# Slice stage of a graph-attention and slice-attention kernel: inverse root by Newton's iteration on GpSimd in place of ScalarE's square root

## The chip, the cores and the metric

One core of one Trainium2 chip. The metric is the device time of one execution in microseconds (us).

## The reference, cut to what matters

The input x has 8192 rows of 256. A graph attention over a sparse 8192x8192 adjacency matrix is added to x; then comes a second layer norm, whose output feeds a slice attention with 8 heads of 64 slices each:

```python
x = x + gnn(layernorm(x), adj, ...)
xn = (x - mean(x)) / sqrt(var(x) + 1e-5)
sw = softmax((xn @ W_x.T + b_x per head @ W_slice.T + b_slice) / temp)   # 64 slices per head
st = einsum(fx, sw) / (sw.sum(rows) + 1e-5)      # then a small scan over slices, and back
```

Only the layer norm of the second line is touched by the change, and in it the term 1 / sqrt(var + eps).

## The kernel before

The kernel runs stages one after the other. The one in question, the slice stage, walks over 66 places: 64 tiles of 128 rows and two extra tiles ("exceptions", e = 0 and 1) for rows which the graph stage could not finish and which are computed anew beside the loop. One pass of the loop is called a turn here, numbered i from 0 to 65. Each engine runs its own program, written out by hand for all turns, and the engines meet only at semaphores. Every engine takes its program strictly in order.

In turn i
- ScalarE (`exponentials`, `copy_weights`, `copy_rows`, `normalise`): eight exponentials of tile i, the copy of the transposed weights of tile i-1 out of PSUM into `sw_t`, the copy of transposed rows i+3, and the normalisation of tile i+4, which needs `rstd` and `less` (minus mean times rstd) of its group. In every eighth turn (2, 10, ..., 50) `norm.root` (L226) stands between the copy and the normalisation. It takes the square roots of the next group of eight tiles at once, on 128x8. Square root and exponential live in different tables of ScalarE, and a table load stands ahead of each when it follows the other.
- VectorE (`shift`, `weights`, `look_ahead`, `extras`): adds the bias and finds the minimum of tile i (L1288, L1289), makes the weights `sw` of tile i-1 (L1296, L1301), gathers the statistics of the group ahead, and does the steps of the exceptions (L1208 to L1234). `look_ahead(i + 3)` finishes the variance in turns 1, 9, ..., 49 (L221, L222) and inverts the root two turns later (L231, L235, L237).
- TensorE: logits of tile i+2 (L1406), transposes of tile i+3 (L1399), transposes and sums of tile i-1 (L1415, L1418), and for an exception four matmuls per turn in six turns (L1429; turns 31 to 36 and 49 to 54).
- GpSimd: adds `sw` of tile i to `slice_sum` (L1501), then the `extras` of turn i+1: in eight turns of each exception (18 to 25 and 36 to 43) three indirect gathers of neighbour rows (L1480), in six turns a scaling (L1130, turns 29 to 34 and 47 to 52), and once, after turn 39, a reduction of a flag over partitions (L1508).
- SyncE stores `sw_t` to DRAM (L1520). ScalarE waits for the store of two tiles before, as `sw_t` has two buffers.

The gathered rows are needed by VectorE in turns 28 and 46 (L1231):

```python
elif r == X_SOFT + 1:
    dve.wait_ge(xnear_in, 16 * KX * (e + 1))
    soft_step(v.tensor_tensor(xz[:], xnear[:, :, C:ROW], xs[:], ALU.add))
```

Of the kernel before, what the change touches and what calls it, by code (L numbers as in the profile page):

```python
# [14 lines left out]
P = 128  # L15
# [17 lines left out]
TQ = 8  # L33
# [25 lines left out]
PRE_BLOCKS = 5  # L59
APART = 5  # L60
EPS = 1e-5
BIG = 2.0 ** 100


# [12 lines left out]
ALU = mybir.AluOpType  # L77
ACT = mybir.ActivationFunctionType
F32 = mybir.dt.float32
U32 = mybir.dt.uint32  # L80
# [20 lines left out]
class Chain:  # L101
# [16 lines left out]
    def step(self, ins):  # L118
        self.n += 1
        return ins.then_inc(self.sem, 1)  # L120
# [40 lines left out]
def build(nc, t):  # L161
    N = t["x"].shape[0]
    NT = N // P
    XQ = NT // TQ
# [7 lines left out]
    with ExitStack() as ctx:  # L172
        def sb(name, shape, dt=F32, c=ctx):
            return c.enter_context(nc.sbuf_tensor(name, shape, dt))

        def sem(name):
            return ctx.enter_context(nc.semaphore(name))
# [12 lines left out]
        root_var = sb("root_var", [P, 2, TQ])  # L190
        mean = sb("mean", [P, NT + TQ])
        rstd = sb("rstd", [P, NT + TQ])
        less = sb("less", [P, NT + TQ])

        class Norm:


            def __init__(self, name, x, negated=False):
                self.x, self.negated = x, negated
                self.gate, self.collected, self.aggregated = pace, sem(f"{name}_collected"), sem(f"{name}_aggregated")  # L200
                self.var_done, self.std_done = sem(f"{name}_var"), sem(f"{name}_std")
                self.inverted, self.rstd_done = sem(f"{name}_inverted"), sem(f"{name}_rstd")

            def collect(self, dve, q, j):

# [11 lines left out]
            def add_eps(self, dve, q, n=TQ):  # L217
# [3 lines left out]
                nc.vector.tensor_copy(mean[:, ds(q * TQ, TQ)], moments[:, :, 0])  # L221
                nc.vector.tensor_scalar(root_var[:, 0, :], moments[:, :, 1], EPS, None, ALU.add).then_inc(self.var_done, 1)  # L222

# [15 lines left out]
            def turn(self, dve, q, j):  # L239
# [9 lines left out]
                if j == TQ // 2 + 1:  # L249
                    self.invert(dve, q)  # L250

            def turn_early(self, dve, q, j):

                if j <= TQ // 2:
                    self.turn(dve, q, j)
                if j == TQ // 2 + 2:
                    self.invert(dve, q)

            def first(self, dve):

# [39 lines left out]
        with ExitStack() as c1:  # L300
# [31 lines left out]
            norm = Norm("first", x_sb)  # L332
# [207 lines left out]
        with ExitStack() as c2:  # L540
# [41 lines left out]
            with ExitStack() as c7:  # L582
# [10 lines left out]
                negated, merged_raw, packed_scaled = sem("negated"), sem("merged_raw"), sem("packed_scaled")  # L593
# [464 lines left out]
        with ExitStack() as c4:  # L1058
# [14 lines left out]
            norm = Norm("second", x_sb, True)  # L1073
# [66 lines left out]
            with nc.Block() as block:  # L1140
                @block.vector
                def _(dve):
# [106 lines left out]
                    def statistics(e, r):  # L1249

                        at = slice(NT + e, NT + e + 1)
                        if r == X_STAT:
# [4 lines left out]
                            v.tensor_copy(mean[:, at], xmoments[:, 0:1])  # L1257
                            v.tensor_scalar(xroot[:, 0:1], xmoments[:, 1:2], EPS, None, ALU.add).then_inc(xvar_done, 1)
                        elif r == X_STAT + 2:
# [69 lines left out]
                @block.scalar  # L1329
                def _(act):  # L1330
                    def normalise(i):
                        tile = tile_at[i]
                        wait(act, t1_done, i - 7)
                        if tile < NT:
                            act.wait_ge(norm.rstd_done, tile // TQ + 1)
                        else:
                            act.wait_ge(xnegated, tile - NT + 1)
                        nc.scalar.activation(xn[:, i % 8, :], x_sb[:, tile, :], ACT.Identity, bias=less[:, tile:tile + 1],
                                             scale=rstd[:, tile:tile + 1]).then_inc(xn_done, 1)

                    def copy_rows(i):
                        act.wait_ge(xt_done, i + 1)
                        wait(act, logit_done, i - 3)
                        nc.scalar.copy(xn_t[:, i % 4, :], p_t[:]).then_inc(xt_copied, 1)

                    def exponentials(i):
                        u = i % 2
                        wait(act, sw_done, i - 1)
                        act.wait_ge(shifted, i + 1)
                        for h in range(H):  # L1350
                            at = slice(h * G, (h + 1) * G)
                            ins = nc.scalar.activation(ex[:, u, at], logit[:, u, at], ACT.Exp, bias=top[:, u, NEG_MAX, h:h + 1],  # L1352
                                                       scale=-1.0, accum_out=top[:, u, SUM, h:h + 1])
                        ins.then_inc(ex_done, 1)

                    def copy_weights(i):
                        u = i % 2
                        wait(act, swt_stored[u], (i // 2) * 16)
                        act.wait_ge(swt_done, i + 1)
                        nc.scalar.copy(sw_t[:, u, :], p_s[u][:]).then_inc(swt_copied, 1)  # L1360

                    def extras(i):
                        for e, r in extra(i, X_SOFT + 1):
                            if r == 0:
                                act.wait_ge(xsoft, e * XS + XT)
                                wait(act, xscaled, e * XG)
                                nc.scalar.activation(xw[:], xz[:], ACT.Exp).then_inc(xexped, 1)
                        for e, r in extra(i, X_STAT + 1):
                            if r == 0:
                                act.wait_ge(xvar_done, e + 1)  # L1370
                                nc.scalar.activation(xroot[:, 1:2], xroot[:, 0:1], ACT.Sqrt).then_inc(xroot_done, 1)

                    norm.root(act, 0)
                    for i in range(4):
                        normalise(i)
                    for i in range(3):
                        copy_rows(i)
                    for i in range(PLACES):
                        exponentials(i)
                        if i > 0:  # L1380
                            copy_weights(i - 1)
                        if i + 3 < PLACES:
                            copy_rows(i + 3)
                        if i % TQ == 2 and i // TQ + 1 < XQ:
                            norm.root(act, i // TQ + 1)
                        if i + 4 < PLACES:
                            normalise(i + 4)
                        extras(i)
                    copy_weights(PLACES - 1)
                    act.wait_ge(t1_done, PLACES)  # L1390
                    nc.scalar.copy(t1[:, 1, :], p_1[1][:]).then_inc(t1_copied, 1)
# [58 lines left out]
                def _(pool):  # L1450
# [34 lines left out]
                    def extras(tile):  # L1485
                        for e, r in extra(tile, 0):
                            if r == X_LIST and e + 1 < EXC:
                                fetch(e + 1)
                            if X_PICK <= r < X_PICK + KX // 3:
                                gather(e, range(3 * (r - X_PICK), 3 * (r - X_PICK) + 3))  # L1490
                            if X_SCALE <= r < X_SCALE + XG:
                                pool.wait_ge(xnormed, e + 1)
                                xscale(nc.gpsimd, r - X_SCALE).then_inc(xscaled, 1)

                    def add(tile):
                        pool.wait_ge(sw_done, tile + 1)
                        if tile == 0:
                            nc.gpsimd.tensor_copy(slice_sum[:], sw[:, 0, :]).then_inc(sum_done, 1)
                        else:
                            pool.wait_ge(sum_done, tile)  # L1500
                            nc.gpsimd.tensor_tensor(slice_sum[:], slice_sum[:], sw[:, tile % 4, :], ALU.add).then_inc(sum_done, 1)  # L1501
                    fetch(0)
                    for i in range(PLACES):
                        add(i)
                        extras(i + 1)
                        if i == X_FLAG + 1:
                            pool.wait_ge(flag_max, 1)
                            nc.gpsimd.partition_all_reduce(over_flag[:], over_flag[:], P, bass.bass_isa.ReduceOp.max).then_inc(flag_all, 1)  # L1508
# [31 lines left out]
        with nc.If(flag > 0):  # L1540
# [132 lines left out]
          with ExitStack() as c9:  # L1673
# [23 lines left out]
            with nc.Block() as block:  # L1697
# [16 lines left out]
                def _(dve):  # L1714
# [6 lines left out]
                    def tile(i):  # L1721
# [3 lines left out]
                        step(v.bn_aggr(moments[:, 0, :], stat6[:, 0, :]))  # L1725
                        step(v.tensor_scalar(root_var[:, 0, 0:1], moments[:, 0, 1:2], EPS, None, ALU.add))
                        hold(dve, aa, i * AA + 1)
# [58 lines left out]
        with ExitStack() as c5:  # L1786
# [22 lines left out]
            with nc.Block() as block:  # L1809
# [114 lines left out]
                def _(dve):  # L1924
# [91 lines left out]
                    step(v.scalar_tensor_tensor(sq[:], y_sb[:], 1.0, y_sb[:], ALU.mult, ALU.mult, accum_out=ms[:, 0:1]))  # L2016
                    step(v.tensor_scalar(ms[:, 1:2], ms[:, 0:1], 1.0 / S, EPS, ALU.mult, ALU.add))
                    assert step.n == NV_MS, step.n
# [150 lines left out]
```

## Time and profile before

| | |
|---|---|
| median of 3 runs | 1850.45 us (1841.69 to 1850.93) |
| the profiled execution, its own time | 1847.81 us |
| its span | 1846.0 us |
| busy over the span: TensorE, VectorE, ScalarE, GpSimd | 88%, 79%, 70%, 61% |
| mean granted clock of TensorE | 0.957 |
| slice stage | about 1289 to 1650 us |

The shares are averages over stages of different kind. A timeline row has the start in us from the span's beginning, the duration, the engine, the line of the code, the operation with output and input, and in brackets the engine's idle time before it and what ended it.

### The profile page before, as it was taken

The page shows a single profiled execution, that of the slowest core. Times are in us where ns is not written, and L with a number is a line of the kernel's source. Part 1 is how long each engine was busy: PE and PEld are TensorE (multiplying, and loading weights), DVE is VectorE, ACT ScalarE, POOL GpSimd, SP SyncE. Part 2 cuts the span into 40 slices and gives each one's busy share as a digit, 9 for nine tenths or more (in the row PEclk, how much of TensorE's full clock was granted, in tenths as well). Part 3 has the DMA queues.
Part 4 walks back from the last instruction along what each step waited for, and adds up shares of the span by engine and source line. Part 5 has one row for each costly group of instructions (what it writes and reads, how often), then busy time and mean ns, then how long its engine had stood idle before and what let it go on. Part 6 is the DMA issues. An engine that isn't in the chain of part 4 may idle for free. (4 is left out here: it accounts for less than half of the span.)

```text
span 1846.0 us, 24236 instructions
## 1 busy us (share of the span) xinstructions
PE 1621.9 (88%) x5826; PEld 1003.1 (54%) x5826; DVE 1466.0 (79%) x4233; ACT 1300.2 (70%) x1893; POOL 1127.7 (61%) x983
## 2 busy tenths in 40 slices
PE   7997799999999999999999999973888987966998
PEld 6784355555555555555555555552444543535777
DVE  5663799999999999999999999987698865436222
ACT  2335988898889888898889888830898776851000
POOL 2333777777788888887777777874338546320720
PEclk9998999999999999999999999986999998986899
DMA  7576989999899999999999999932335231140576
GB/s 185 189 249 241 354 332 346 352 342 339 335 359 347 342 341 348 352 349 337 342 351 347 336 335 353 350 105 84 133 119 186 69 100 45 46 172 1 155 208 178
DMA packets 150168, 463.91 MB, mean 251 GB/s; under 512 B 33546, under 2 KB 103455, under 8 KB 141605
## 3 DMA queue, kind: packets, MB, share of 16 engines
q1 hardware_dynamic: 105808, 369.47, 52.8%
q0 software_dynamic: 33792, 83.86, 15.1%
q10 hardware_dynamic: 10448, 9.26, 1.5%
q8 instruction: 42, 0.69, 0.2%
q14 instruction: 78, 0.63, 0.1%
HBM read 428.97 MB, written 51.65 MB: 260 GB/s over the span
## 5 line engine op out<-in xcount | busy, mean ns | idle before, releaser
L765 POOL DMA_INDIRECT near<-node_table,column x576 | 733.1, 1273 | 212.7 <-issue 160.2
L736 ACT ACTIVATE seen<-adj 128x5120 bf16<-128x5120 f32 (+1 forms) x128 | 462.0, 3609 | 2.0
L731 ACT ACTIVATE seen<-adj 128x8192 bf16<-128x8192 f32 x64 | 450.0, 7031 | 16.4 <-PEq L346 10.3
L658 PE MATMUL p_f<-adj,fold_diag 128*128 128x512 f32 x768 | 390.7, 617 | 12.4 <-PEq L346 10.1
L658 PE MATMUL p_f<-half,fold_diag 128*128 128x512 f32 x640 | 299.9, 600 | 0.0
L678 PE MATMUL p_o<-near,ident 128*128 128x256 f32 x1280 | 293.9, 386 | 3.1 <-DVE near L580 3.1
L678 PEld LDWEIGHTS p_o<-near,ident 128*128 128x128 f32 x1280 | 247.9, 194 | 64.4 <-issue 32.2
L1352 ACT ACTIVATE ex<-logit,top 128x64 f32<-128x64 f32 x528 | 175.7, 338 | 16.7 <-DVE top L1289 16.5
L580 DVE TENSOR_TENSOR near<-near,w 128x1280 f32<-128x1280 f32 x128 | 185.1, 1488 | 2.2
L658 PEld LDWEIGHTS p_f<-half,fold_diag 128*128 128x128 f32 x640 | 117.5, 191 | 125.0 <-issue 125.0
L1501 POOL TENSOR_TENSOR slice_sum<-slice_sum,sw 128x512 f32<-128x512 f32 x65 | 82.8, 1273 | 163.0 <-DVE sw L1301 155.5
L813 DVE SCALAR_TENSOR_TENSOR half<-adj 128x2560 f32<-128x2560 f32 x64 | 181.2, 2830 | 0.0
L1406 PE MATMUL p_l<-wct,b_xn_t 128*128 128x512 f32 x264 | 136.4, 643 | 44.3 <-DVE top L1289 23.0
L658 PEld LDWEIGHTS p_f<-adj,fold_diag 128*128 128x128 f32 x768 | 130.8, 193 | 71.9 <-issue 64.8
L1418 PE MATMUL p<-sw,b_xn 128*128 128x512 f32 x264 | 126.3, 601 | 0.0
L2060 PE MATMUL p_y<-z_out,big 128*128 128x256 f32 x528 | 119.0, 383 | 6.5 <-DVE ob L2074 4.8
L742 ACT ACTIVATE w<-z 128x136 f32<-128x136 f32 x64 | 20.2, 316 | 141.3 <-DVE z L933 141.3
L2060 PEld LDWEIGHTS p_y<-z_out,big 128*128 128x128 f32 x528 | 98.2, 190 | 27.6 <-DVE ob L2074 11.5
L1406 PEld LDWEIGHTS p_l<-wct,b_xn_t 128*128 128x128 f32 x264 | 51.2, 202 | 112.0 <-issue 69.4
L537 POOL TENSOR_TENSOR x_sb<-x_sb,br 128x256 f32 x64 | 46.6, 727 | 100.3 <-DVE xn L267 100.2
L796 DVE MAX8 leaders<-p_f 128x8 f32<-128x256 f32 x256 | 90.6, 416 | 15.6 <-PE p_f L658 15.6
L2074 DVE TENSOR_TENSOR ob<-x,p_y 128x256 f32<-128x256 f32 x64 | 26.4, 420 | 94.7 <-DMA out<-ob 56.3
(323 smaller groups left out, 2598.9 us busy)
## 6 DMA issues: line engine op xcount, KB each, us to landing
adj<-in_adj SPq DMA_DIRECT2D x64, 4096.0 KB
slice_weights_t<-sw_t SPq DMA_DIRECT2D x66, 256.0 KB, 2.0
big<-slice_weights_t SPq DMA_DIRECT2D x66, 256.0 KB, 3.1
near<-node_table,column POOLq DMA_INDIRECT x576
node_table<-row_out SPq DMA_DIRECT2D x64, 132.0 KB, 3.4
resid<-residual_rows SPq DMA_DIRECT2D x64, 132.0 KB, 3.2
near<-node_table SPq DMA_DIRECT2D x64, 132.0 KB, 14.4
x_rows<-resid SPq DMA_DIRECT2D x64, 128.0 KB, 2.6
```

The costliest lines, as they stand in the source:

```text
L580: return eng.tensor_tensor(rows, rows, weight.unsqueeze(3).broadcast_to([P, n, H, D]), ALU.mult)
L658: mm = pe.matmul(p_f[u][:, side * SPAN:(side + 1) * SPAN], fold_diag[:, g * P:(g + 1) * P], src[:, block * SPAN:(block + 1) * SPAN], start ...
L678: mm = pe.matmul(p_o[u][:], by, near[:, n + k, 0:C], start=k == 0, stop=k == SLOTS - 1)
L731: nc.scalar.activation(seen[:], adj[:, u, :], ACT.Sign, accum_out=count[:, tile:tile + 1]).then_inc(counted, 1)
L736: nc.scalar.activation(seen[:, at], adj[:, tile % 2, at], ACT.Abs, accum_out=totals[:, part, tile:tile + 1]).then_inc(counted, 1)
L765: pool.indirect_dma_start(out=near[:, tile % NEARS * SLOTS + k, :], out_offset=None, in_=node_table, in_offset=bass.IndirectOffsetOnAxis(a ...
L796: ins = v.max(leaders[:, 0, 8 * c:8 * c + 8], p_f[u][:, c * QW:(c + 1) * QW])
L813: ins = v.scalar_tensor_tensor(half[:, u, :], adj[:, u, 0:width], 2.0 ** (16 * APART), adj[:, u, far:far + width], ALU.mult, ALU.max)
L1352: ins = nc.scalar.activation(ex[:, u, at], logit[:, u, at], ACT.Exp, bias=top[:, u, NEG_MAX, h:h + 1], scale=-1.0, accum_out=top[:, u, SUM ...
L1406: mm = pe.matmul(p_l[tile % 2][:], xn_t[:, tile % 4, b * P:(b + 1) * P], wct[:, b, :], start=b == 0, stop=b == 1)
L1418: mm = pe.matmul(p_1[b][:], xn[:, tile % 8, b * P:(b + 1) * P], sw[:, tile % 4, :], start=tile == 0, stop=tile == PLACES - 1)
L2060: mm = pe.matmul(p_y[u % 2][:], wt[:, u, q * P:(q + 1) * P], z_out[:, q, :], start=q == 0, stop=q == 3)
```

## The change

For the second layer norm alone, and for all groups but the first, the chain square root (ScalarE), reciprocal, product and copy (VectorE) is replaced. VectorE makes a first guess from the bits of the variance with two operations, in the turn in which the variance is ready (`guess`, called from `turn_early`). GpSimd refines it with four passes of Newton's iteration and makes `rstd` and `less` (`refine`), each operation waiting for the one before it. The exceptions' own root and the first group keep the old way.

```diff
--- before.py
+++ after.py
@@ -59,6 +59,7 @@
 PRE_BLOCKS = 5
 APART = 5
 EPS = 1e-5
+REFINE = 17
 BIG = 2.0 ** 100
 
 
@@ -191,6 +192,8 @@
         mean = sb("mean", [P, NT + TQ])
         rstd = sb("rstd", [P, NT + TQ])
         less = sb("less", [P, NT + TQ])
+        bits = sb("bits", [P, TQ], U32)
+        trial = sb("trial", [P, TQ])
 
         class Norm:
 
@@ -200,6 +203,8 @@
                 self.gate, self.collected, self.aggregated = pace, sem(f"{name}_collected"), sem(f"{name}_aggregated")
                 self.var_done, self.std_done = sem(f"{name}_var"), sem(f"{name}_std")
                 self.inverted, self.rstd_done = sem(f"{name}_inverted"), sem(f"{name}_rstd")
+                if negated:
+                    self.halved, self.guessed, self.refined = sem(f"{name}_halved"), sem(f"{name}_guessed"), sem(f"{name}_refined")
 
             def collect(self, dve, q, j):
 
@@ -249,12 +254,33 @@
                 if j == TQ // 2 + 1:
                     self.invert(dve, q)
 
+            def guess(self, dve, q):
+                dve.wait_ge(self.var_done, q + 1)
+                nc.vector.tensor_scalar(bits[:], root_var[:, 0, :].bitcast(U32), 1, None, ALU.logical_shift_right).then_inc(self.halved, 1)
+                dve.wait_ge(self.halved, q)
+                nc.vector.tensor_scalar(root_var[:, 1, :].bitcast(U32), bits[:], -1.0, float(0x5F3759DF), ALU.mult, ALU.add).then_inc(self.guessed, 1)
+
+            def refine(self, pool, q):
+                g = nc.gpsimd
+                var, root, at = root_var[:, 0, :], root_var[:, 1, :], slice(q * TQ, (q + 1) * TQ)
+                step = Steps(pool, self.refined)
+                step.base = (q - 1) * REFINE
+                pool.wait_ge(self.guessed, q)
+                for n in range(4):
+                    step(g.tensor_tensor(trial[:], root, root, ALU.mult))
+                    step(g.tensor_tensor(trial[:], trial[:], var, ALU.mult))
+                    step(g.tensor_scalar(trial[:], trial[:], -0.5, 1.5, ALU.mult, ALU.add))
+                    step(g.tensor_tensor(root if n < 3 else rstd[:, at], root, trial[:], ALU.mult))
+                step(g.tensor_tensor(trial[:], mean[:, at], rstd[:, at], ALU.mult))
+                assert step.n == REFINE
+                g.tensor_scalar(less[:, at], trial[:], -1.0, None, ALU.mult).then_inc(self.rstd_done, 1)
+
             def turn_early(self, dve, q, j):
 
                 if j <= TQ // 2:
                     self.turn(dve, q, j)
-                if j == TQ // 2 + 2:
-                    self.invert(dve, q)
+                if j == TQ // 2:
+                    self.guess(dve, q)
 
             def first(self, dve):
 
@@ -1381,8 +1407,6 @@
                             copy_weights(i - 1)
                         if i + 3 < PLACES:
                             copy_rows(i + 3)
-                        if i % TQ == 2 and i // TQ + 1 < XQ:
-                            norm.root(act, i // TQ + 1)
                         if i + 4 < PLACES:
                             normalise(i + 4)
                         extras(i)
@@ -1502,6 +1526,8 @@
                     fetch(0)
                     for i in range(PLACES):
                         add(i)
+                        if i % TQ == 1 and i // TQ + 1 < XQ:
+                            norm.refine(pool, i // TQ + 1)
                         extras(i + 1)
                         if i == X_FLAG + 1:
                             pool.wait_ge(flag_max, 1)
```

GpSimd's program from turn 39's gathers to turn 41's (the gathers write a part of `big`, which holds the exceptions' neighbour rows). Before:

```order
L1480 DMA big<-node_table,xcolumn 128x264 x3
L1508 ISA
L1508 ISA over_flag<-over_flag 128x1
L1501 ISA
L1501 TENSOR_TENSOR slice_sum<-slice_sum,sw 128x512
L1480 DMA big<-node_table,xcolumn 128x264 x3
L1501 TENSOR_TENSOR slice_sum<-slice_sum,sw 128x512
L1480 DMA big<-node_table,xcolumn 128x264 x3
```

The same engine and place now, from turn 40's gathers on, eleven rows that only repeat the pass left out:

```order
L1504 DMA big<-node_table,xcolumn 128x264 x3
L1525 TENSOR_TENSOR slice_sum<-slice_sum,sw 128x512
L270 TENSOR_TENSOR trial<-root_var 128x8
L271 TENSOR_TENSOR trial<-trial,root_var 128x8
L272 TENSOR_SCALAR trial<-trial 128x8
L273 TENSOR_TENSOR root_var<-root_var,trial 128x8
...
L273 TENSOR_TENSOR rstd<-root_var,trial 128x8
L274 TENSOR_TENSOR trial<-mean,rstd 128x8
L276 TENSOR_SCALAR less<-trial 128x8
L1504 DMA big<-node_table,xcolumn 128x264 x3
```

Eighteen operations now stand between turn 41's addition and the gathers of turn 42.

ScalarE's program in turn 2, between the copy of the transposed rows and the exponentials of turn 3. Before:

```order
L1344 COPY b_xn_t<-b_p_t 128x256
L226 ACT_TABLE_LOAD
L226 ACTIVATE root_var<-root_var 128x8
L1338 ACTIVATE b_xn<-x,less,rstd 128x256
L1352 ACT_TABLE_LOAD
L1352 ACTIVATE ex,top<-logit,top 128x64 x8
```

Now:

```order
L1386 COPY sw_t<-p_s 128x512
L1370 COPY b_xn_t<-b_p_t 128x256
L1364 ACTIVATE b_xn<-x,less,rstd 128x256
L1378 ACTIVATE ex,top<-logit,top 128x64 x8
L1386 COPY sw_t<-p_s 128x512
```

The root and both table loads are gone. GpSimd's first chain, in turn 1, has one row more than the others, an ISA row of the kind that also stands before and after the flag's reduction:

```order
L1525 TENSOR_TENSOR slice_sum<-slice_sum,sw 128x512
L270 TENSOR_TENSOR trial<-root_var 128x8
L271 TENSOR_TENSOR trial<-trial,root_var 128x8
L272 ISA
L272 TENSOR_SCALAR trial<-trial 128x8
L273 TENSOR_TENSOR root_var<-root_var,trial 128x8
```

Behind it the chain goes on as in the other turns.

## Rows read from the trace of the kernel before

**Rows 1.** Timeline of ScalarE, turns 41 to 43: start us, us, engine, line, operation

```profile
1513.12 0.34 ACT L1352 ACTIVATE ex<-logit,top 128x64 f32<-128x64 f32 x1
...
1517.01 0.35 ACT L1352 ACTIVATE ex<-logit,top 128x64 f32<-128x64 f32 x1
...
1520.52 1.28 ACT L226 ACT_TABLE_LOAD   x1
...
1522.53 1.28 ACT L1352 ACT_TABLE_LOAD   x1
1523.83 0.35 ACT L1352 ACTIVATE ex<-logit,top 128x64 f32<-128x64 f32 x1
```

**Rows 2.** Timeline of TensorE, two turns without extra matmuls

```profile
1557.86 1.88 PE L1406 MATMUL p_l<-wct,b_xn_t 128*128 128x512 f32 x4
...
1561.95 1.88 PE L1406 MATMUL p_l<-wct,b_xn_t 128*128 128x512 f32 x4
```

**Rows 3.** Timelines of TensorE and GpSimd around turn 34

```profile
1469.16 1.91 POOL L1130 TENSOR_TENSOR big<-big,xw 128x1024 f32<-128x1024 f32 x1
...
1479.45 1.89 PE L1429 MATMUL p_xn<-big,ident 128*128 128x256 f32 x8
...
1485.27 1.89 PE L1429 MATMUL p_xn<-big,ident 128*128 128x256 f32 x8
```

**Rows 4.** Timeline of ScalarE: idle us before a row, and what ended it

```profile
1316.62 0.59 ACT L1360 COPY sw_t<-p_s 128x512 f32<-128x512 f32 x1 [0.76 <-DMA slice_weights_t<-sw_t]
...
1395.76 0.59 ACT L1360 COPY sw_t<-p_s 128x512 f32<-128x512 f32 x1 [2.94 <-DMA slice_weights_t<-sw_t]
```

**Rows 5.** Timeline of VectorE, turn 11

```profile
1350.76 0.20 DVE L231 RECIPROCAL root_var<-root_var 128x8 f32<-128x8 f32 x1 [1.42 <-ACT root_var L226]
...
1355.22 0.20 DVE L1296 RECIPROCAL top<-top 128x8 f32<-128x8 f32 x1 [0.73 <-ACT ex L1352]
```

**Rows 6.** Groups of GpSimd by form: count, busy us, mean ns, idle before

```profile
L1501 POOL TENSOR_TENSOR slice_sum<-slice_sum,sw 128x512 f32<-128x512 f32 x65 | 82.8, 1273 | 163.0 <-DVE sw L1301 155.5 <-issue 7.0
...
L537 POOL TENSOR_TENSOR x_sb<-x_sb,br 128x256 f32 x64 | 46.6, 727 | 100.3 <-DVE xn L267 100.2
...
L2163 POOL MEMSET const-float32-1.0<- 128x1 f32 x1 | 0.1, 99 | 0.0
```

**Rows 7.** Timeline of GpSimd, turns 17 to 25

```profile
1384.00 1.27 POOL L1501 TENSOR_TENSOR slice_sum<-slice_sum,sw 128x512 f32<-128x512 f32 x1 [1.73 <-DVE sw L1301]
1388.09 1.27 POOL L1501 TENSOR_TENSOR slice_sum<-slice_sum,sw 128x512 f32<-128x512 f32 x1 [2.81 <-DVE sw L1301]
1389.51 3.09 POOL L1480 DMA_INDIRECT big<-node_table,xcolumn  x1
...
1397.09 1.29 POOL L1501 TENSOR_TENSOR slice_sum<-slice_sum,sw 128x512 f32<-128x512 f32 x1
...
1428.90 1.27 POOL L1501 TENSOR_TENSOR slice_sum<-slice_sum,sw 128x512 f32<-128x512 f32 x1
1430.33 1.28 POOL L1480 DMA_INDIRECT big<-node_table,xcolumn  x1 [0.16 <-POOL slice_sum L1501]
...
1433.30 1.00 POOL L1480 DMA_INDIRECT big<-node_table,xcolumn  x1 [0.30 <-issue]
```

**Rows 8.** Timeline of VectorE, turns 19 and 28

```profile
1389.38 2.34 DVE L1208 TENSOR_TENSOR picked<-keys,key 128x2112 f32<-128x2112 f32 x1
...
1436.43 0.35 DVE L1231 TENSOR_TENSOR xz<-big,xs 128x192 f32<-128x192 f32 x1
```

**Rows 9.** Timelines of GpSimd and VectorE, turns 40 to 46

```profile
1524.14 1.25 POOL L1501 TENSOR_TENSOR slice_sum<-slice_sum,sw 128x512 f32<-128x512 f32 x1 [7.00 <-issue]
...
1529.82 1.27 POOL L1501 TENSOR_TENSOR slice_sum<-slice_sum,sw 128x512 f32<-128x512 f32 x1
...
1544.59 1.00 POOL L1480 DMA_INDIRECT big<-node_table,xcolumn  x1 [0.30 <-issue]
...
1546.78 0.36 DVE L1231 TENSOR_TENSOR xz<-big,xs 128x192 f32<-128x192 f32 x1 [8.95 <-DMA big<-node_table,xcolumn]
```

## The prediction

> **What bounds the stretch now.** The change touches the slice stage alone (about 1289 to 1650 us), so the page's busy shares, averages over very different stages, say little. I read the timeline of that stretch engine by engine, then the list of waits. A "turn" is one pass of the 66-turn loop; an interval is measured from the first exponential of one turn to that of the next.
>
> On ScalarE an undisturbed turn lasts 3.89 us (1513.12 to 1517.01), and the turn with the square root 6.82 us (1517.01 to 1523.83) [rows 1]. So one root with its two table loads costs 2.93 us of ScalarE, and the seven that go cost 20.5 us. That is the gross gain. The reader should see in [rows 1] that each table load lasts 1.28 us and that the exponential starts 1.30 us after the second one starts: nothing is hidden behind it. The Trainium skill, "ScalarE: Activation LUTs", section "What ACT_TABLE_LOAD costs", puts a switch at about 2.66 us, load and drain together; fourteen switches would then be an estimated 37 us gross, and turn 10's gain below about twice what I take. The trace does not agree: 1.30 us from load to next instruction.
>
> What becomes the bound when these 2.93 us go differs by place.
> - TensorE's own turn is 4.09 us (1557.86 to 1561.95) [rows 2]. Over eight turns that is 32.7 us against ScalarE's 8 x 3.89 + 2.93 = 34.05 us, so where nothing else binds one root gives back only 1.3 us, not 2.9.
> - Turns 34 and 50 lie where TensorE also sums an exception's neighbours: its rows stand 5.82 us apart, the next matmul group following at once [rows 3]. The reload hides there: gain 0.
> - In the turn after 2 and in the one after 18 ScalarE waits for the store of weights two turns earlier, by 0.76 and 2.94 us [rows 4]. These waits end when a DMA lands, and this landing does not move with ScalarE. An earlier ScalarE waits longer: gain 0 in turn 2, and in turn 18 none.
> - In turn 10 VectorE is next. It idles 1.42 us for the root and 0.73 us for the late exponentials, 2.15 us in all [rows 5]; that is its slack. The two guess operations cost about what the reciprocal, product and copy cost that go (two or three short operations and one wait either way); I charge 0.3 us for them. Gain 1.8 us.
> - Turns 26 and 42 stand inside GpSimd's gathers of neighbour rows, treated next.
>
> **What the change adds: a chain on GpSimd's queue.** Eighteen operations on 128x8, each waiting for the one before, in turns 1, 9, 17, 25, 33, 41 and 49, after that turn's addition and before its gathers or scalings. The trace has no such operation. Two-input operations of 256 and 512 elements took 727 and 1273 ns; the straight line through them leaves 0.18 us at no elements, so 0.20 us at 8. The cheapest one-input operation, a memset of one element, took 99 ns [rows 6]. The gap after a finished addition, when the queue waits for its semaphore, is 0.16 us [rows 7]. Thirteen two-input steps at 0.36 us and five one-input steps at 0.26 us are 6.0 us; I add 0.5 us because one VectorE product of two SBUF tensors is likely to hold the chain, as the long first gather shows (3.09 us beside VectorE's 2.34 us comparison, against 1.00 us) [rows 7, 8]. **R = 6.5 us.** The bounds: 18 x (0.10 + 0.10) = 3.6 us if every step is like the memset and gaps are short, 18 x (0.20 + 0.35) = 10 us if a gap is twice that seen.
>
> The order shows one more ISA row ahead of the first one-input operation, of the kind that stands before the change of code at the flag's reduction, where GpSimd stood 7.00 us before its next addition [rows 9]. In turn 1 that makes the chain up to 13.5 us long. Its result is wanted by the normalisation of tile 8 in turn 4, three turns on: 3 x 3.89 + 2.93 + 0.76 us, 15.4 us after turn 1's addition [rows 1, 4]; GpSimd has little else there. I cost it at nothing, but only 2 us of cover are left.
>
> **Where R falls.** In turns 1, 9, 33 and 49 GpSimd has room. In 33 the scaling behind the chain (1469.16 to 1471.07) is used by TensorE only at 1479.45, 8.4 us later [rows 3], and R is less. The other three are not free:
>
> *Turn 17.* With turn 10's gain the addition starts at 1384.00 - 1.8 = 1382.2 and ends at 1383.5; the chain ends at 1390.0; the next addition, before at 1388.09, ends at 1391.4. It used to be preceded by 2.81 us of idle, which are now used. The first gather used to stand 2.1 us behind VectorE's comparison [rows 7, 8]; it now comes after it. From the end of that addition to the next one took 7.7 us (1389.4 to 1397.09); without the 2.1 us it is some 5.7 us, so the addition that started at 1397.09 starts at 1397.1: this chain has eaten exactly the gain of turn 10, and no more.
>
> *Turn 25.* From 1397.09 to 1434.3 GpSimd's queue has no idle for data: three gathers and an addition take 5.3 us, longer than a turn of the other engines. The chain goes between the addition of 1428.90 and the last three gathers [rows 7], which end R + 0.15 later, less some 0.4 us of holds: at 1440.6. VectorE needs them in turn 28 at 1436.43 [rows 8]. In the second exception the last gather ends at 1545.6 and the waiting operation starts at 1546.78, so a landing takes 1.2 us [rows 9]; here the rows are there at 1441.8. The shift after turn 28 is +5.4 us against before. The reload saved in turn 26 only makes VectorE wait longer.
>
> *Turn 41.* GpSimd is the bound from about 1505 on: code change, gathers, additions in one line, and VectorE stands idle for 8.95 us until the last gather lands [rows 9]. The chain stands between 1531.1 and the next gathers, so the whole R + 0.15 = 6.6 us is added, and turn 42's saved reload is lost in the same wait. The normalisation of tile 48, which now waits for this chain, is late by less than that and lies beside it.
>
> The sum: 5.4 + 6.6 = 12.0 us slower. A longer idle of TensorE in turn 28 may cost a few slow matmuls after it; I leave that to the range. The profiled execution took 1847.81 us (span 1846.0), 2.6 us under the median of the runs, 1850.45; the difference is made against the former and put on the latter: **1862.5 us**. With R = 3.6 it would be about +4 us (turn 17 then gives 1.8 us back, turn 28 comes at +1), with R = 10 about +20.
>
> **Rivals.**
> 1. *The reloads come back* (faster). If the two DMA landings moved with their issue and the last gathers had slack that the rows don't show, the roots would give 2.93 us in turns 2, 10, 18, 26 and 42: 14.7 us, 1836; with TensorE's floor of 1.3 us each it is 6.5 us, 1844. For it: ScalarE is the busy engine in the plain turns. Against: an idle of 8.95 us on VectorE behind the gathers. It decides only if R is under some 1 us.
> 2. *The chain is short* (no measurable change): R of 3 to 5 us. Then +3 to +8 us, 1853 to 1859. For it: the memset at 0.10 us.
> 3. *The chain is long*: gaps like the 0.30 us between gathers [rows 7], R = 9 to 10; then turn 1's chain, with its code load, also outlasts the cover, by 1 to 2 us: 1872. If each switch between one-input and two-input operations loaded code anew, it would be tens of us per chain and over 2000 us; the order has only the one row, so I give it next to nothing.
> 4. *Port contention*: VectorE's 66 products of two SBUF tensors held by GpSimd's small operations, as the gather was held by VectorE (3.09 us against 1.00 us [rows 7]). Seven chains, each with one hold of at most the longest two-input step and its neighbours, 0.7 us: 5 us more on top of the forecast, 1867. The Trainium skill, "SBUF — State Buffer", section "SBUF: two separate sides", says that the two engines take a shared port pair as an exclusive lock, so that the later one waits for the whole instruction; by this rule the held gather is what one would see, and the trace agrees.
>
> **How the numbers follow.** No change and change can be told apart at about 0.5%, 9.3 us. The forecast with rival 4 has 0.55, rival 3 0.08, rival 2 0.29, rival 1 0.08. Slower by over 0.5% needs R over 5.3 us: 0.62. Within: 0.30 (rival 2 and a little of the rest). Faster: 0.08. The range leaves out rival 1's better half and the far end of 3: 1849 to 1876; the likeliest case's own is 1857 to 1869.
>
> **What the changed profile would show.** Fourteen table loads fewer, and no exponential interval of 6.8 us. Eighteen short GpSimd rows after the addition in turn 41, start to end near 6.5 us. VectorE's wait for the gathers in turn 28, none before, near 8 us; in turn 46 about 15 to 18 us instead of 8.95. ScalarE's waits for stores longer by about 3 us in turns 3 and 19. If the wait of turn 28 is missing, the arithmetic of turn 25 is wrong; if the chains last under 4 us, R is, and the time with it.

## The result and the profile after

| | before | after |
|---|---|---|
| median of 6 runs each, us | 1850.68 (1841.69 to 1850.98) | 1863.30 (1860.55 to 1867.29) |
| ratio | | 1.0076, 95% interval 1.0059 to 1.0093 |
| the profiled execution: own time, span | 1847.81, 1846.0 | 1866.17, 1864.3 |
| slice stage, first exponential of turn 0 to that of turn 65 | 345.85 us | 359.09 us |

The change costs 12.6 us, 0.76%. The profiled executions differ by more, 18.4 us. The slice stage accounts for 13.2 us of that (359.09 - 345.85). Ahead of the stage the changed kernel was 1.6 us quicker, and behind it 6.7 us slower (201.2 and 207.8 us), in a stretch that ends in stores to DRAM. That stretch runs the same code in both kernels, and over the thirteen executions profiled for this document it took 197 to 209 us, with no clear relation to the number of chains. So I compare stages by *shifts*: the first exponential of a turn, counted from that of turn 0, against the same number of before. Where nothing of the change stands ahead (turn 9 in the runs that still have the first root) two executions agree within 0.3 us. A store that lands late can move one by more; where that happened, it is said.

The page of the changed kernel, its first lines and two of its groups (count | busy us, mean ns | idle before):

```profile
span 1864.3 us, 24322 instructions
PE 1625.0 (87%) x5826; PEld 1003.7 (54%) x5826; DVE 1477.7 (79%) x4226; ACT 1281.5 (69%) x1872; POOL 1155.1 (62%) x1109
...
L1378 ACT ACTIVATE ex<-logit,top 128x64 f32<-128x64 f32 x528 | 175.7, 338 | 23.1 <-DVE top L1315 23.0
...
L1525 POOL TENSOR_TENSOR slice_sum<-slice_sum,sw 128x512 f32<-128x512 f32 x65 | 83.7, 1288 | 135.2 <-DVE sw L1327 127.3
```

ScalarE lost its work (1281.5 us busy, 1300.2 before; 14 table loads of 1.28 us fewer) and did not become faster. GpSimd's idle before its additions fell from 163.0 [rows 6] to 135.2 us: the chains went into it, and where they did not fit they moved what stands behind them. Where that is shows in the list of waits (engine, line, releaser: us in total, times, longest):

```profile
DVE xz L1257 <- DMA big<-node_table,xcolumn: 22.6, 2, 16.9
...
ACT xw L1393 <- DVE xz L1260: 18.8, 2, 13.7
...
ACT sw_t L1386 <- DMA slice_weights_t<-sw_t: 15.5, 3, 6.4
...
POOL slice_sum L1525 <- issue: 7.1, 1, 7.1
...
ACT b_xn L1364 <- POOL less L276: 4.2, 1, 4.2
```

VectorE's wait for the gathers, once and 8.95 us long before [rows 9], is there twice. The two rows that answer to [rows 8, 9], from VectorE's timeline:

```profile
1441.82 0.40 DVE L1257 TENSOR_TENSOR xz<-big,xs 128x192 f32<-128x192 f32 x1 [5.71 <-DMA big<-node_table,xcolumn]
...
1558.35 0.36 DVE L1257 TENSOR_TENSOR xz<-big,xs 128x192 f32<-128x192 f32 x1 [16.90 <-DMA big<-node_table,xcolumn]
```

And the cause of the second, GpSimd's timeline in turn 41, where the gathers used to follow the addition by 0.16 us:

```profile
1535.80 1.28 POOL L1525 TENSOR_TENSOR slice_sum<-slice_sum,sw 128x512 f32<-128x512 f32 x1
1537.03 0.21 POOL L270 TENSOR_TENSOR trial<-root_var 128x8 f32<-128x8 f32 x1
...
1541.91 0.20 POOL L273 TENSOR_TENSOR rstd<-root_var,trial 128x8 f32<-128x8 f32 x1
1542.19 0.20 POOL L274 TENSOR_TENSOR trial<-mean,rstd 128x8 f32<-128x8 f32 x1
1542.48 0.26 POOL L276 TENSOR_SCALAR less<-trial 128x8 f32<-128x8 f32 x1
1543.26 1.10 POOL L1504 DMA_INDIRECT big<-node_table,xcolumn  x1 [0.52 <-issue]
```

A step lasts 0.20 us and the next starts 0.28 us after it (1541.91, 1542.19, 1542.48), whether it has one input or two. The eighteen steps take 5.71 us, and the first gather starts 6.2 us after the addition's end.

The shift over the stage: -2.9 us in turn 3, back to +0.2 in turn 4; -2.5 in turn 11, still -2.4 in turn 17; +7.1 in turn 29; +7.4 in turns 37 to 39; +4.6 in turn 43; +13.1 in turn 47; +13.2 at the end. Each root that is gone does show as a turn shortened by 2.6 us or more, and all but turn 10's are taken back within four turns.

### The profile page after: what moved, and what is told of

Its sections match the earlier page's. It is cut to its first block and busy times, and to the rows that moved or that the text cites. A ratio compares the mean times of both kernels' runs of the same rounds, so it can differ in the third digit from the quotient of the medians.

```text
span 1864.3 us, 24322 instructions
## 1 busy us (share of the span) xinstructions
PE 1625.0 (87%) x5826; PEld 1003.7 (54%) x5826; DVE 1477.7 (79%) x4226; ACT 1281.5 (69%) x1872; POOL 1155.1 (62%) x1109
## 5 line engine op out<-in xcount | busy, mean ns | idle before, releaser
L1525 POOL TENSOR_TENSOR slice_sum<-slice_sum,sw 128x512 f32<-128x512 f32 x65 | 83.7, 1288 | 135.2 <-DVE sw L1327 127.3
```

## The experiments

The theory, as the prediction had it: **the queue**. A chain costs time where GpSimd's queue has gathers behind it that VectorE will wait for, and nothing elsewhere. The rivals: **contention** (the small steps slow VectorE wherever they stand), and **the passes don't matter** (something fixed, such as loading code or the first wait, is the cost). The groups that a version refines on GpSimd are listed in CHAINED; the others keep the square root. All versions with such a list have this edit:

```diff
+CHAINED = [1, 2, 5, 7]
...
-                if j == TQ // 2:
-                    self.guess(dve, q)
+                if q in CHAINED:
+                    if j == TQ // 2:
+                        self.guess(dve, q)
+                elif j == TQ // 2 + 2:
+                    self.invert(dve, q)
...
+                        if i % TQ == 2 and i // TQ + 1 < XQ and i // TQ + 1 not in CHAINED:
+                            norm.root(act, i // TQ + 1)
...
-                        if i % TQ == 1 and i // TQ + 1 < XQ:
+                        if i % TQ == 1 and i // TQ + 1 in CHAINED:
```

### Chains only where GpSimd is free, and only where it is not

Groups 1, 2, 5, 7 are turns 1, 9, 33, 49.

> The chain only for the groups of turns 1, 9, 33 and 49, where GpSimd has no gathers; the groups of turns 17, 25 and 41 keep the square root and its two table loads. Queue theory (the loss is gathers that come later on GpSimd's queue): turn 10's gain of 2.4 us stays and nothing is lost, slice stage 2.4 us shorter than before, about 1848 us. Contention theory (small GpSimd operations hold VectorE wherever they stand): four of seven chains keep four sevenths of the loss, stage 6 to 8 us longer, about 1857 us. Reload theory (the reloads are worth 2.93 us wherever they go): about 12 us shorter.

The complement, turns 17, 25 and 41:

```diff
+CHAINED = [3, 4, 6]
```

> The other half: the chain only for the groups of turns 17, 25 and 41, the square root for the rest. Queue theory: all of the loss stays and turn 10's gain goes, which had given GpSimd's chain of turn 17 its head start; stage 15 us longer than before, about 1865 us, no faster than the changed kernel. Contention theory: three sevenths, 6 to 7 us longer, about 1857 us.

Measured: 1845.68 us for the first (10 runs) against 1848.94 (19 runs), ratio 0.9987 (0.9972 to 1.0001), shift at the end -2.9 us; 1865.57 us for the second (4 runs), ratio 1.0092 (1.0059 to 1.0125), shift +15.1. Together they make -2.9 + 15.1 = 12.2, against 13.2 with all seven. In the stage the free four are not only harmless, they give the one gain there is (in the whole time the interval of their ratio still reaches one); the other three chains carry the whole loss. VectorE's rows in the first, to be read beside [rows 8, 9]: no wait in turn 28, and the old one in turn 46.

```profile
1431.97 0.35 DVE L1264 TENSOR_TENSOR xz<-big,xs 128x192 f32<-128x192 f32 x1
...
1542.30 0.36 DVE L1264 TENSOR_TENSOR xz<-big,xs 128x192 f32<-128x192 f32 x1 [8.97 <-DMA big<-node_table,xcolumn]
```

### Two and eight passes in place of four

```diff
-REFINE = 17
+REFINE = 9
...
-                for n in range(4):
+                for n in range(2):
```

> Two Newton passes in place of four, all else as changed: ten operations in a chain, not eighteen, 8 x 0.28 = 2.2 us less. Queue theory: three chains (17, 25, 41) stand on the path one behind the other, so the stage is 6.7 us shorter than that of the changed kernel, about 6.5 us over before: 1857 us. If only turns 25 and 41 count, 4.5 us shorter. If the long chain only lies beside other work, no change: 1863 us.

```diff
-REFINE = 17
+REFINE = 33
...
-                for n in range(4):
+                for n in range(8):
```

> Eight passes in place of four, 34 operations in a chain: 16 x 0.28 = 4.5 us more in each. Queue theory: three chains on the path, 13.4 us over the changed kernel, and 1 to 2 us more as the chain of turn 33 now outlasts the 8.4 us that its scaling has: 1878 us. If only turns 25 and 41 count: 1872 us. If all seven chains count: 1895 us.

Two passes: 1852.21 us, ratio 1.0014 (0.9998 to 1.0030), shift +2.9. Eight: 1885.23 us, ratio 1.0184 (1.0149 to 1.0219), shift +38.1. The loss goes with the number of steps, so nothing fixed is most of it. But neither size was right: two passes gave back 10.4 us where I expected 6.7, and eight cost some 10 us more than expected. The chains say why in the first case. In turn 41 two, four and eight passes last 3.09, 5.71 and 10.7 us, some 0.32 us per step rather than the bare 0.28, which I put down to holds beside VectorE's operations; in turn 17 the short one is held by one long operation and not by two (5.15 us against 9.93). Two chains shorter by 2.6 us and one by 4.8 make 10.0. In the second case the same queue met another reader. The row behind turn 33's chain in GpSimd's timeline with eight passes, and TensorE's timeline there:

```profile
1499.28 1.90 POOL L1156 TENSOR_TENSOR big<-big,xw 128x1024 f32<-128x1024 f32 x1
```

```profile
1501.23 3.35 PE L1453 MATMUL p_xn<-big,ident 128*128 128x256 f32 x7 [4.14 <-POOL big L1156]
```

The scaling behind turn 33's chain, which had 8.4 us to spare [rows 3], is now late and TensorE waits for it: the shift grows by 8.4 us from turn 36 to 37, where with four passes it grows by 1.0. The scaling behind turn 49's chain is late in the same way (TensorE waits 3.00 us, and the shift is 2.8 us more than with four passes from there on). Another 3 us are a lost lead: turn 17 stands at +0.7 us and not at -2.4. Some 2 of them came with a store that landed 1 us later in turn 3, as in a run with four passes below; the rest appears in turn 12 and stays open. "Free" is a quantity: turn 33 takes 5.6 us of chain for nothing and 10.65 us not.

### Turn 17's chain added to the free four, and turn 25's moved behind the gathers

```diff
+CHAINED = [1, 2, 3, 5, 7]
```

> The chain in turns 1, 9, 17, 33 and 49; the groups of turns 25 and 41 keep the square root. It tells the part of turn 17 from that of turn 25. In the changed kernel the addition of turn 25 started 1.7 us late against the stage's start, and the chain behind it took 6.3 us. Queue theory: only the 1.7 us less 0.9 us of old slack reach turn 28; stage about 1 us longer than before, 1850 us. If turn 17's chain itself is most of the loss of turn 28 (through its holds behind VectorE's long products): 4 us or more, 1853 us.

```diff
+CHAINED = [1, 2, 3, 4, 5, 7]
...
-                        if i % TQ == 1 and i // TQ + 1 < XQ:
+                        if i % TQ == 1 and i // TQ + 1 in CHAINED and i != 25:
                             norm.refine(pool, i // TQ + 1)
                         extras(i + 1)
...
+                        if i == 25:
+                            norm.refine(pool, 4)
```

> As the run with the chain in turn 17, and the chain of turn 25 as well, but written behind the last three gathers instead of ahead of them: the same instructions, another place in GpSimd's queue; turn 41 keeps the square root. Queue theory: the gathers land as without the chain, so the stage is as long as in that run within 1 us, about 1850 us. If it is the amount of work on GpSimd or its hold on VectorE that costs, the 6 us are there in this order too: 1856 us.

Measured: 1850.02 us, ratio 1.0003 (0.9984 to 1.0023), shift +3.2; and 1848.76 us, ratio 1.0002 (0.9983 to 1.0020), shift +3.3. The second has one chain more and its stage is as long. GpSimd's timeline of it, and VectorE's row:

```profile
1435.41 1.01 POOL L1513 DMA_INDIRECT big<-node_table,xcolumn  x1 [0.30 <-issue]
1436.44 0.21 POOL L274 TENSOR_TENSOR trial<-root_var 128x8 f32<-128x8 f32 x1
...
1441.91 0.23 POOL L280 TENSOR_SCALAR less<-trial 128x8 f32<-128x8 f32 x1
1442.12 4.36 POOL L1534 TENSOR_TENSOR slice_sum<-slice_sum,sw 128x512 f32<-128x512 f32 x3
```

```profile
1438.11 0.35 DVE L1264 TENSOR_TENSOR xz<-big,xs 128x192 f32<-128x192 f32 x1
```

The same eighteen steps, three gathers later in the queue: no wait in turn 28, where it was 5.71 us. The small steps stand beside VectorE's work in either place (5.70 us for the chain here, 6.28 there), so contention is not what the 5.7 us were. The fairest partner is the changed kernel, which has the same chains up to here and the same lead: turn 29 stands at +7.1 us there and at +1.3 here. The new place is not free, however. The additions that now wait, three of them in one row, are wanted by nobody soon, but they hold VectorE's operations beside them, which last 0.75 and 0.36 us in the run with the free four:

```profile
1442.21 1.72 DVE L1334 SCALAR_TENSOR_TENSOR sw<-ex,keep,top 128x512 f32<-128x512 f32 x1
...
1445.28 1.42 DVE L1274 TENSOR_TENSOR xw<-xw,xstat 128x192 f32<-128x192 f32 x1
```

The shift goes from +1.3 us in turn 29 to +3.1 in turn 33, where in the changed kernel it grew by 0.3. So of the 5.8 us won in turn 28 some 4.3 were kept. The first of the pair was a puzzle: turn 29 at +2.7 us, between the 1 of my sum and the 4 of the other reading. Its lead in turns 15 to 17 was 0.5 us and not 2.4, since its turns 5 to 8 came 2 us late in this execution (a store landed 1 us later in turn 3). That called for the chain without any lead.

### One chain alone

```diff
+CHAINED = [3]
```

> One chain only, in turn 17; six groups by square root, so turn 10's gain is away too. Read from the profile, shift of the first exponential of turn 29 against before. My prediction's working for turn 17: the chain eats 1.8 us, and 0.9 us of slack is left before the gathers are late, so +0.9 us. By the runs so far (2.7 us with the chain in turn 17 and turn 10's 2.4 us of lead): some 5 us, of which 3 to 4 are GpSimd steps held by VectorE's two long products.

```diff
+CHAINED = [4]
```

> One chain only, in turn 25. Prediction's working: the gathers land R + 0.15 - 0.4 late, less 0.9 us of slack: with the measured 6.3 us of chain +5.1 us at turn 29, all of it a new wait of VectorE, and the reload of turn 26 saved for nothing. If the reload's 2.9 us came through: +2.2 us.

```diff
+CHAINED = [6]
```

> One chain only, in turn 41. Prediction's working: the whole chain is added to VectorE's wait in turn 46, with the measured 5.7 us +5.7 us at turn 47 and to the end of the stage, and turn 42's saved reload (2.9 us earlier in turns 43 to 45) is gone again there. If VectorE's 9 us wait had room: 0 or less.

One execution each, 1847.27, 1847.30 and 1854.79 us, with 1849.45 for the kernel before beside them; such single times say nothing here, the shifts do. VectorE's waits in the first two in turn 28, in the third in turn 46:

```profile
1438.41 0.36 DVE L1264 TENSOR_TENSOR xz<-big,xs 128x192 f32<-128x192 f32 x1 [4.21 <-DMA big<-node_table,xcolumn]
```

```profile
1441.06 0.40 DVE L1264 TENSOR_TENSOR xz<-big,xs 128x192 f32<-128x192 f32 x1 [5.72 <-DMA big<-node_table,xcolumn]
```

```profile
1551.56 0.36 DVE L1264 TENSOR_TENSOR xz<-big,xs 128x192 f32<-128x192 f32 x1 [16.86 <-DMA big<-node_table,xcolumn]
```

The shifts are +3.3 us (turn 29) for turn 17's chain, +5.3 (turn 29) for turn 25's, +5.6 (turn 47) for turn 41's. At the end of the stage +3.6, +3.9 and +4.8 are left. In turns 29 and 47 the last two come as worked out (5.1 and 5.7 expected), though 0.8 us of turn 41's is gone again by the end. For turn 17's chain neither figure was right, the prediction's 0.9 nor the 5 of the runs so far. Counted in GpSimd's own queue, from turn 0's first exponential to the start of the first exception's last gather (issued behind turn 25's addition, in turn 27 of ScalarE): 134.3 us before, 138.4 with turn 17's chain (+4.1), 140.6 with turn 25's (+6.2), 142.3 with all seven (+8.0). VectorE had 0.9 us of slack there: that gather started at 1298.98 + 134.3 = 1433.3, landed at some 1435.5 (1.00 us, and 1.2 us to land), and was wanted at 1436.43 [rows 7, 8]. So 8.0 - 0.9 = 7.1 us is the shift of turn 29, and 8.0 is 6.2 for turn 25, 4.1 for turn 17, and, as the difference, 2.3 back from turn 10's lead of 2.4.

### The passes on VectorE

Three passes, run by VectorE right behind its guess:

```diff
-REFINE = 17
+REFINE = 13
...
+                self.refine(dve, q)
...
-                g = nc.gpsimd
+                g = nc.vector
...
-                for n in range(4):
+                for n in range(3):
...
-                        if i % TQ == 1 and i // TQ + 1 < XQ:
-                            norm.refine(pool, i // TQ + 1)
```

> The same iteration on VectorE, right behind the guess, three passes: fourteen short operations of some 0.3 us, 4.5 us per group, and none on GpSimd. Queue theory: the waits for gathers in turns 28 and 46 go back to those of before (none, and 9 us), and only VectorE's own path pays: turns 9 to 15 and 24 to 28, where it had 1 to 3 us of room, lose 2 to 3 us each less turn 10's gain; stage 2 to 5 us over before, about 1853 us. If small operations cost wherever VectorE and GpSimd share a port, moving them changes little: 1863 us.

```profile
1304.76 0.17 DVE L271 TENSOR_TENSOR trial<-root_var 128x8 f32<-128x8 f32 x1
1304.96 0.17 DVE L272 TENSOR_TENSOR trial<-trial,root_var 128x8 f32<-128x8 f32 x1
...
1307.39 0.17 DVE L277 TENSOR_SCALAR less<-trial 128x8 f32<-128x8 f32 x1
```

VectorE's timeline in turn 1: fourteen steps in 2.80 us, 0.20 us apart. The waits for the gathers are those of before (none in turn 28, 9.04 us in turn 46), so with the chains off GpSimd's queue the added waits are gone. But VectorE is needed in every turn, and the shift grows by 2.5, 3.3, 3.3 and 5.2 us on reaching turns 2, 10, 18 and 26, before the missing root gives any back: what the root cost ScalarE, VectorE now costs. Shift at the end +7.5 us, above the 2 to 5 expected. The median is 1862.11 us, ratio 1.0073 (1.0046 to 1.0099). Its four times are 1855.43 (the profiled one), 1861.67, 1862.54 and 1862.62: the other three are 6 to 7 us longer than the one I can read, and what they do there stays open.

### The parts that gain, put together

Three passes, chains in the free four turns, the square root in the other three groups; and the second exception's own square root in turn 56 replaced by the same guess on VectorE and thirteen steps on GpSimd, as nothing waits behind them there:

```diff
+CHAINED = [1, 2, 5, 7]
...
-                            if r == 0:
+                            if r == 0 and e == 0:
...
+                        if i == X_FIRST + X_EACH + X_STAT:
+                            pool.wait_ge(norm.guessed, len(CHAINED) + 1)
...
+                            for n in range(3):
+                                xstep(g.tensor_tensor(xtrial[:], root, root, ALU.mult))
...
+                            g.tensor_scalar(less[:, at], xtrial[:], -1.0, None, ALU.mult).then_inc(xnegated, 1)
```

> A version that should beat both: the chain with three passes only in turns 1, 9, 33 and 49, the square root in turns 18, 26 and 42, and for the second exception (turn 57, where two table loads stand in a turn of 7.03 us with no gathers about) a guess on VectorE and a chain on GpSimd too. Queue theory: 2.9 us of the run with the free turns, and 2.9 us more in turn 57, TensorE's 4.09 us in place of 7.03 us: stage 5.8 us shorter than before, about 1843 us. Reload theory adds nothing to that; if the small operations cost by themselves, 1847 us.

```profile
1603.70 0.19 POOL L1554 TENSOR_TENSOR xtrial<-xroot 128x1 f32<-128x1 f32 x1
...
1607.70 0.23 POOL L1559 TENSOR_SCALAR less<-xtrial 128x1 f32<-128x1 f32 x1
```

Measured: 1845.79 us (12 runs) against 1848.44 (29 runs), ratio 0.9984 (0.9967 to 1.0001), shift -6.0 us as expected: 2.9 as in the first experiment, and 2.9 more in turn 57, which fell from 7.03 to 4.09 us. Against the changed kernel it is some 17 us faster (by the two ratios to the kernel before, 0.9984 and 1.0076; the two were not run side by side). Against the kernel before it is ahead by 2.65 us in the medians, with an interval that just reaches one: the shift of the stage is plain, the gain in the whole time not settled.

## Why the prediction came out right, and where a step was off

1862.5 us was forecast and 1863.3 measured; the difference to before was 12.0 forecast and 12.6 measured (13.2 in the stage). The mechanism, two waits for the gathers that grow by what GpSimd's queue is late, is what the runs show. That the sum came within 1 us is in part luck: turn 28 was put 1.7 us too low and turn 41 0.8 us too high. Its terms:

| step | forecast | measured |
|---|---|---|
| turn 2, turns 34 and 50 | 0 | 0 |
| turn 10 | -1.8 | -2.4 |
| R, with holds | 6.5 (6.0 and 0.5 of hold) | 5.43 to 6.28 (5.0 bare); 9.93 in turn 17 |
| net of turns 10 and 17, in the queue | 0 | +1.8 (4.1 - 2.3) |
| turn 28, against before | +5.4 | +7.1 |
| turn 41 | +6.6 | +5.8 |
| end of the stage | +12.0 | +13.2 |

- **The gross gain** of 2.93 us a root holds: turn 3's first exponential comes 2.93 us early. In turns 3 and 19 the wait for the store took it, as forecast (3.85 and 6.44 us, before 0.76 and 2.94 [rows 4]), ScalarE's timeline:

```profile
1315.18 0.59 ACT L1386 COPY sw_t<-p_s 128x512 f32<-128x512 f32 x1 [3.85 <-DMA slice_weights_t<-sw_t]
...
1392.88 0.59 ACT L1386 COPY sw_t<-p_s 128x512 f32<-128x512 f32 x1 [6.44 <-DMA slice_weights_t<-sw_t]
```

- **Turn 10** gave 2.4 us instead of 1.8. I had taken VectorE's idle of 2.15 us as its slack, less 0.3 us for the guess. But the guess (0.38 us, two rows of 0.17) is cheaper than what it replaces (0.60 us in the group that keeps the old way), so it adds 0.2 us and takes none: 2.15 + 0.2 = 2.4.
- **The step that missed is turn 17**: "this chain has eaten exactly the gain of turn 10, and no more". It cost the queue 4.1 us alone, 1.8 more than the lead. The collision was seen and priced at 0.5 us for the whole chain; it was 5 us (9.93 less the bare 5.0 below), of which the two longest two-input operations of VectorE, a comparison and a product, make 4. The two timelines, GpSimd's and VectorE's:

```profile
1384.62 2.19 POOL L271 TENSOR_TENSOR trial<-trial,root_var 128x8 f32<-128x8 f32 x1
1386.90 0.20 POOL L272 TENSOR_SCALAR trial<-trial 128x8 f32<-128x8 f32 x1
...
1389.11 2.20 POOL L274 TENSOR_TENSOR trial<-mean,rstd 128x8 f32<-128x8 f32 x1
```

```profile
1384.40 2.35 DVE L1234 TENSOR_TENSOR picked<-keys,key 128x2112 f32<-128x2112 f32 x1
...
1388.89 2.36 DVE L1238 TENSOR_TENSOR picked<-picked,vals 128x2112 f32<-128x2112 f32 x1
```

  Each of the two steps, 0.20 us elsewhere, starts 0.22 us after one of them and ends with it. The rows of [rows 7, 8] had shown the same with a gather; I had used that row to say what the chain would free, and not asked which of its own steps would now stand in the gather's place. I had also left out the second operation on the other side of the sum. In the kernel before it held the third gather, from GpSimd's and VectorE's timelines:

```profile
1394.20 2.87 POOL L1480 DMA_INDIRECT big<-node_table,xcolumn  x1 [0.30 <-issue]
```

```profile
1393.86 2.35 DVE L1212 TENSOR_TENSOR picked<-picked,vals 128x2112 f32<-128x2112 f32 x1
```

  With the chain ahead both gathers are free, and from one addition's end to the next it takes 3.9 us (1392.86 to 1396.76), not the 5.7 of my sum. So the step had two wrong terms, the chain 3.4 us too short and the gathers behind it 1.8 us too long, and the miss in the queue is what is left of them. The Trainium skill, "SBUF — State Buffer", section "SBUF: two separate sides", has a VectorE operation with two SBUF inputs and a GpSimd one take the shared ports for a whole instruction, whichever starts first. The trace agrees: 2.19 us beside a comparison of 2.35 us.
- **R**: the step was right (0.20 us), the gap was not: 0.08 us between steps, not 0.16, and one-input steps are no cheaper. Bare that is 17 x 0.28 + 0.20 = 5.0 us; with holds of 0.5 to 1.3 us it came to 5.43 to 6.28. A gap too long and a hold too short made an R that was near.
- **The ISA row** in turn 1, costed at nothing but with up to 7 us at stake, cost nothing. GpSimd's timeline: the one-input step follows 0.10 us behind the step ahead of it.

```profile
1306.17 0.20 POOL L271 TENSOR_TENSOR trial<-trial,root_var 128x8 f32<-128x8 f32 x1
1306.47 0.20 POOL L272 TENSOR_SCALAR trial<-trial 128x8 f32<-128x8 f32 x1
```

- **Turn 28**: the wait was said to be near 8 us and is 5.71, while the shift was said to be 5.4 and is 7.1. VectorE arrived later than I had it: its turns 23 to 25 lengthened to 5.3 to 5.6 us. GpSimd's additions, which the chain of turn 17 had made late, now ran beside VectorE's product of weights. It costs nothing here, since the gathers end that stretch, and it is rival 4's contention in a place where I had not put it. With turn 25's chain behind the gathers the same lengthening is there (3.7 us in turns 23 to 25) and no wait covers it. The product, 0.75 us where it is not held, in turns 22 and 27:

```profile
1406.82 2.52 DVE L1327 SCALAR_TENSOR_TENSOR sw<-ex,keep,top 128x512 f32<-128x512 f32 x1
...
1428.58 2.24 DVE L1327 SCALAR_TENSOR_TENSOR sw<-ex,keep,top 128x512 f32<-128x512 f32 x1
```

- **Turn 41** was forecast with R + 0.15 = 6.6 and a wait of 15 to 18 us; it is 5.8 us and 16.90 us. The normalisation that waits for the chain did so (4.17 us for `less`), and lay beside the wait, as said.
- **The rivals.** "The reloads come back" holds only for the first experiment's four turns, and gives 2.9 us there, not 6.5. "The chain is short" and "the chain is long" are both out by the rows, but two passes show that the first would have been near no change (1.0014). "Port contention" was priced as holds on VectorE, 0.7 us a chain; the larger hold was one on GpSimd, 4.9 us in turn 17's chain.

## What to carry to other kernels

Work that is moved from a busy engine to an idler one costs what stands behind it in the new queue, not what it takes: the same eighteen steps, with the root that they replace, took nothing in four places and 4 to 6 us of the queue in three. Find the places where the target engine issues something that another waits for, and put the work behind that, or leave those instances on the old engine. And where the moved steps read SBUF on GpSimd, look up what VectorE runs in that very stretch: in this case its longest two-input operation, not the mean one, was the length of the hold. Work that is held back on GpSimd can in turn hold VectorE, so the place behind the gathers is better, not free.

## What the runs showed of the hardware

- Small dependent operations on GpSimd: 128x8 lasts 0.20 us and 128x1 0.19 us, one input or two; with a semaphore wait between them they start 0.28 and 0.27 us apart. On VectorE the same 128x8 chain is 0.17 us a step, 0.20 us apart, so a chain of such steps is only 1.4 times as long on GpSimd.
- The holds go both ways and are long against the held operation: 0.20 us became 2.19 us beside VectorE's 2.35 us comparison, and VectorE's 0.75 us product became 2.52 us beside a gather and an addition of GpSimd's (1406.82 to 1409.34; the gather ended at 1407.47 and the addition at 1408.77). A one-input operation is held too: the first of the guess, on 128x8, lasts 0.17 us in turns 1, 9 and 41, and in turns 33 and 49 1.76 us, beside a scaling of 1.92 us on GpSimd (1469.35 to 1471.11 and 1469.16 to 1471.08).
- The one-input step behind an ISA row followed within 0.10 us, while the flag's reduction with its two such rows still cost GpSimd 5.6 us ahead of it and 7.1 us behind it in the same execution.
